# Projecting four of sixteen value tiles in the first stage of a gated attention block on Trainium2

**Profiler page.** How to read it: one execution, slowest core, us unless ns; L and a number is a source line. 1 busy time by engine, 2 the same in 40 slices (tenths; PEclk the granted TensorE clock), 3 DMA queues, 4 the chain that set the end, 5 groups by cost and what they waited for, 6 DMA issues and landing times. The chain is left out here.

```text
span 640.6 us, 8550 instructions; the slowest of 8 cores (634.2 to 640.6 us)
## 1 busy us (share of the span) xinstructions
PE 562.8 (88%) x3238; PEld 379.8 (59%) x3238; DVE 543.9 (85%) x808; ACT 268.9 (42%) x295; POOL 259.6 (41%) x168
## 2 busy tenths in 40 slices
PE   1586599999999999997999988999999799879975
PEld 1353488888888888884567533444444355556642
DVE  2498899999999999997986289999797998999932
ACT  2384232232232322312433111144556498999940
POOL 0168686665766766712111000066568602002100
PEclk9899699999999999997999899998999589999977
DMA  7736365868776857643004200000000200000000
GB/s 206 236 99 137 131 74 92 102 104 89 106 94 95 102 91 100 103 53 82 1 2 100 81 1 1 1 1 1 0 2 2 65 2 2 2 2 1 3 17 16
DMA packets 23906, 38.37 MB, mean 60 GB/s; under 512 B 3541, under 2 KB 8149, under 8 KB 23866
## 3 DMA queue, kind: packets, MB, share of 16 engines
q1 hardware_dynamic: 23866, 37.83, 32.8%
HBM read 37.14 MB, written 0.69 MB: 59 GB/s over the span
## 5 line engine op out<-in xcount | busy, mean ns | idle before, releaser
L515 POOL TENSOR_TENSOR sb_region_c<-sb_region_a,sb_region_b 128x2048 f32<-128x2048 f32 x31 | 116.4, 3754 | 54.2 <-DVE sb_kv_low L613 53.4
L597 PE MATMUL psum<-sb_kv_high,sb_windows_high 128*128 128x512 f32 x320 | 125.7, 393 | 9.0 <-DVE sb_kv_low L613 9.0
L904 PE MATMUL psum<-sb_region_d,sb_region_b 128*128 128x512 f32 x256 | 126.6, 620 | 3.3 <-DVE sb_work L1211 3.3
L551 ACT CAST sb_kv_high<-sb_region_c 128x2048 fp32r<-128x2048 f32 (+1 forms) x35 | 61.5, 1761 | 159.6 <-PE psum L597 147.6
L597 PE MATMUL psum<-sb_kv_low,sb_windows_high 128*128 128x512 f32 x320 | 125.4, 392 | 0.0
L597 PE MATMUL psum<-sb_kv_high,sb_windows_low 128*128 128x512 f32 x320 | 125.4, 392 | 0.0
L1676 DVE TENSOR_SCALAR_CACHE_REDUCE sb_work<-psum,sb_small 128x1024 f32<-128x1024 f32 x64 | 79.6, 1274 | 1.0 <-ACT sb_region_b L1932 0.6
L613 DVE TENSOR_TENSOR sb_kv_low<-sb_region_c,sb_kv_high 128x1792 fp32r<-128x1792 f32 (+1 forms) x34 | 76.9, 2262 | 2.0 <-ACT sb_kv_high L551 1.9
L597 PEld LDWEIGHTS psum<-sb_kv_high,sb_windows_high 128*128 128x128 f32 x320 | 60.7, 190 | 23.1 <-issue 10.2
L649 DVE TENSOR_TENSOR sb_region_c<-psum,sb_turned_ctx 128x2048 f32<-128x2048 f32 x31 | 71.1, 2292 | 2.9
L654 DVE TENSOR_REDUCE sb_region_a<-sb_region_c 128x256 f32<-128x2048 f32 x31 | 70.5, 2273 | 0.0
(11 more groups left out here) (227 smaller groups left out, 837.1 us busy)
## 6 DMA issues: line engine op xcount, KB each, us to landing
sb_windows_high<-k_parts SPq DMA_DIRECT2D x32, 256.0 KB, 5.0
sb_windows_low<-k_parts SPq DMA_DIRECT2D x32, 256.0 KB, 6.2
sb_x<-x SPq DMA_DIRECT2D x4, 1024.0 KB, 13.1
sb_region_c<-ctx SPq DMA_DIRECT2D x16, 256.0 KB, 5.8
sb_turned_ctx<-ctx_turned SPq DMA_DIRECT2D x32, 128.0 KB, 3.3
sb_region_d<-L_xattn_Wkv SPq DMA_DIRECT2D x1, 2048.0 KB, 9.4
sb_keys<-L_ffn_weight SPq DMA_DIRECT2D x1, 1024.0 KB, 6.6
sb_x<-L_ffn_expert_w SPq DMA_DIRECT2D x1, 1024.0 KB
```

Source lines behind the costliest of these rows:

```text
L515: return engine.tensor_tensor(four(m.kv[:, g % 2, :])[:, cbs], v[:, cbs, g, :].unsqueeze(2).to_broadcast(shape), c[:, cbs, g, :].unsqueeze ...
L551: nc.scalar.copy(m.kv_high[:, u, lo * WIDE:hi * WIDE], m.kv[:, u, lo * WIDE:hi * WIDE]).then_inc(kv_high, 1)
L597: last = nc.tensor.matmul(m.psum[:, NC * u + lc, :], weights, rows[:, u, chunk], start=(mc == 0 and n == 0), stop=(mc == lc and n == len(p ...
L904: last = nc.tensor.matmul(out[:, u, :], cT[:, c, t, :], m.w_kv[:, c, column:column + D], start=(c == 0), stop=(c == NC - 1 and n < NT))
```

**Starting point.**

| what | value |
|---|---|
| time, median of 3 runs | 641.94 us (641.52 to 643.64) |
| profiled execution, span of its slowest core | 640.6 us (cores 634.2 to 640.6) |
| TensorE / VectorE busy over the span | 562.8 us (88%) / 543.9 us (85%) |
| first stage | 0 to 64.7 us |
| projection matmuls (L904) | first at 297.2, last at 495.1 us, 256 passes for 128 matmuls |
| 390 to 400 us (values and search) | TensorE 8.68, VectorE 9.58, ScalarE 1.26 us busy of 10 |
| 410 to 420, 430 to 440 us (keys) | VectorE 8.94, 9.55 us busy of 10 |
| one key tile on VectorE (L1197, L1203, L1205, L1211, L1217) | 0.69 + 0.17 + 0.25 + 0.68 + 0.69 us |

**Task.**

```
x = x + tanh(g_xattn[0]) * L0_xattn(layernorm(x), k, fside, ctx, ctx)   # long convolution, 8x8 products, skip term
x = x + tanh(g_ffn[0])   * L0_ffn(layernorm(x), ...)                    # expert choice: top 128 tokens of each of 16 experts
x = x + tanh(g_xattn[1]) * L1_xattn(layernorm(x), ctx, Wq, bq, Wkv, bkv, Wp, bp)
x = x + tanh(g_ffn[1])   * L1_ffn(layernorm(x), weight, bias)           # ternary weights

# inside L1_xattn
kv = (cond @ Wkv + bkv)          # 2048 x 1024: keys in the first 512 columns, values in the last 512
k  = fake_quant(k, per head and token);  v = fake_quant(v, per column over all 2048 tokens)
```

**Modification.** The 1 MB of value weights and the value bias are loaded in the first stage, ahead of the last two blocks of x and of the convolution's filter rows. From loop pass 4 to 15 of that stage TensorE adds one or two parts a pass: four tiles of values, each of four weight matmuls and one that adds the bias; ScalarE copies each out. To make room, context buffers go from 8 to 6, buffers of normalised rows from 4 to 3, PSUM banks for context turns from 3 to 2, and some staging moves to other memory. The filter rows lie over 64 partitions instead of 32. In the third stage only 12 tiles of values are projected (beats 0 to 23), and keys take beats 24 to 55. The routing and the search keep their beats, so that search steps in beats 24 to 31 now share them with keys.

```diff
-C_BUFFERS = 8
+EARLY_TILES = 4
+LATE_TILES = NT - EARLY_TILES
+C_BUFFERS = 6
+XN_BUFFERS = 3
...
-    TURNS = 3
-    X_BANK, C_BANK, SKIP_BANK = 0, TURNS, 2 * TURNS
+    TURNS, C_TURNS = 3, 2
+    X_BANK, C_BANK, SKIP_BANK, VALUE_BANK = 0, TURNS, 2 * TURNS, TURNS + C_TURNS
+
+    FIRST_PART = GROUP
+    PARTS = NC + 1
+
+    def value_parts(t):
+
+        n = t - FIRST_PART
+        if not 0 <= n < 3 * EARLY_TILES:
+            return []
+        return [(n // 3, part) for part in range(2 * (n % 3), min(2 * (n % 3) + 2, PARTS))]
...
             for t in range(GROUP, C_BUFFERS):
                 load_c(t)
+            sp.dma_start(m.w_kv[:, :, D:], io["L1_xattn_Wkv"].rearrange("(c p) n -> p c n", p=P)[:, :, D:]).then_inc(w_v_loaded, 16)
+            sp.dma_start(m.early_bias, io["L1_xattn_bkv"][D:2 * D].unsqueeze(0)).then_inc(w_v_loaded, 16)
             load_x(2)
             load_x(3)
-            sp.dma_start(m.k_rows, io["k_reversed"]).then_inc(k_loaded, 16)
+            sp.dma_start(m.k_rows, halves(io["k_reversed"])).then_inc(k_loaded, 16)
...
+            def project_early(tile, part):
+
+                out = ps[:, VALUE_BANK, :]
+                if part == 0:
+                    if tile == 0:
+                        pe.wait_ge(w_v_loaded, 32)
+                    else:
+
+
+                        pe.wait_ge(early_taken, tile)
+                    pe.wait_ge(cT_taken, tile + 1)
+                if part < NC:
+                    nc.tensor.matmul(out, cT[:, part, tile, :], m.w_kv[:, part, D:], start=(part == 0), stop=False)
+                else:
+                    nc.tensor.matmul(out, m.ones[0:1, :], m.early_bias, start=False, stop=True).then_inc(early_done, 1)
...
             for t in range(NT):
                 turn_x(t)
-                if t + TURNS < NT:
-                    turn_c(t + TURNS)
+                if t + C_TURNS < NT:
+                    turn_c(t + C_TURNS)
                 if t:
                     sum_skip(t - 1)
+                for tile, part in value_parts(t):
+                    project_early(tile, part)
             sum_skip(NT - 1)
...
+            def take_early(tile):
+
+                act.wait_ge(early_done, tile + 1)
+                at = (LATE_TILES + tile) * D
+                nc.scalar.copy(m.region_c[:, at:at + D], ps[:, VALUE_BANK, :]).then_inc(early_taken, 1)
...
-            sp.dma_start(m.w_kv, io["L1_xattn_Wkv"].rearrange("(c p) n -> p c n", p=P)).then_inc(m.w_kv_loaded, 16)
+            sp.dma_start(m.w_kv[:, :, 0:D], io["L1_xattn_Wkv"].rearrange("(c p) n -> p c n", p=P)[:, :, 0:D]).then_inc(m.w_kv_loaded, 16)
...
-    VALUE_BEATS, BEATS = 2 * NT, 4 * NT
+    VALUE_BEATS = 2 * LATE_TILES
+    BEATS = VALUE_BEATS + 2 * NT
...
-    REACH = range(3, VALUE_BEATS + 3, 2)
-    RANGE = REACH[-1]
+    REACH = {**{5 + 4 * i: LATE_TILES + i for i in range(EARLY_TILES)}, **{2 + 2 * (t + 1): t for t in range(LATE_TILES)}}
+    REACHED = sorted(REACH)
+    RANGE = REACHED[-1]
...
+    def ctx_tile(t):
+
+        return (t + EARLY_TILES) % NT
```

More of the change, by code:

```diff
@@ L123, in allocate @@
     m.c_stage = c[:, 0:C_BUFFERS * D].rearrange("p (u n) -> p u n", u=C_BUFFERS)
-    m.xn_stage = c[:, 4096:4096 + GROUP * D].rearrange("p (u n) -> p u n", u=GROUP)
-    m.skip_stage = c[:, 6144:6144 + GROUP * D].rearrange("p (u n) -> p u n", u=GROUP)
+    m.xn_stage = c[:, 3072:3072 + XN_BUFFERS * D].rearrange("p (u n) -> p u n", u=XN_BUFFERS)
+    m.skip_stage = [*(c[:, at:at + D] for at in range(4608, 6144, D)), d[:, 3072:3072 + D]]
     m.norm_stage = c[:, 4096:6144].rearrange("p (u n) -> p u n", u=4)
-    m.xT_stage, m.mix_stage = (c[:, at:at + 1024].rearrange("p (u n) -> p u n", u=2) for at in (6144, 7168))
     m.values = c.rearrange("p (t n) -> p t n", t=NT)
     m.w_kv = d.rearrange("p (c n) -> p c n", c=NC)
-    m.k_rows, *m.k_parts_of_rows = (d[0:NG, i * ROW:(i + 1) * ROW] for i in range(3))
+    m.k_rows, *m.k_parts_of_rows = (d[0:2 * NG, 2 * D * i:2 * D * i + ROW // 2] for i in range(3))
     m.k_parts_of_rows = [t.bitcast(F32R) for t in m.k_parts_of_rows]
+    m.early_bias = m.ternary[0:1, 2:4, :].rearrange("p c n -> p (c n)").bitcast(F32)
     m.n_int = b[:, 0:2048].bitcast(I16).rearrange("p (u n) -> p u n", u=2)
@@ L193, in allocate_later @@
     work = sb("work", [P, 4096])[:]
+    m.xT_stage, m.mix_stage = (work[:, at:at + 1024].rearrange("p (u n) -> p u n", u=2) for at in (0, 1024))
     m.k_work = work[:, 1024:2048].rearrange("p (u n) -> p u n", u=2)
@@ L231, in load_and_transpose @@
     k_loaded = sem("k_loaded")
+    w_v_loaded = sem("value_weights_loaded")
+    early_done = sem("early_values_done")
+    early_taken = sem("early_values_taken")
     k_high_ready = sem("k_high_ready")
@@ L249, in load_and_transpose, with halves @@
     skip_added = sem("skip_added")
+    def halves(rows):
+        return rows.rearrange("g (h n) -> (g h) n", h=2)
     x_dram = io["x"].rearrange("b (s p) d -> p (b s) d", p=P)
@@ L308, in _ @@
                     for part, rows in enumerate(m.k_parts_of_rows):
-                        sp.dma_start(io["k_parts"][part], rows.bitcast(F32)).then_inc(k_stored, 16)
+                        sp.dma_start(halves(io["k_parts"][part]), rows.bitcast(F32)).then_inc(k_stored, 16)
             sp.wait_ge(k_stored, 32)
@@ L341, in skip_product @@
                     dve.wait_ge(skip_added, t - GROUP + 1)
-                nc.vector.scalar_tensor_tensor(m.skip_stage[:, u, :], m.xn_stage[:, u, :], m.skip_w[:, t % NQ:t % NQ + 1],
+                nc.vector.scalar_tensor_tensor(m.skip_stage[t % GROUP], m.xn_stage[:, t % XN_BUFFERS, :], m.skip_w[:, t % NQ:t % NQ + 1],
                                                m.c_stage[:, t % C_BUFFERS, :], ALU.mult, ALU.mult).then_inc(skip_products, 1)
@@ L347, in skip_gate @@
                 dve.wait_ge(skip_sums, t + 1)
-                nc.vector.scalar_tensor_tensor(m.skip_stage[:, t % GROUP, :], ps[:, SKIP_BANK + t % 2, :], m.gates[:, 0:1],
+                nc.vector.scalar_tensor_tensor(m.skip_stage[t % GROUP], ps[:, SKIP_BANK + t % 2, :], m.gates[:, 0:1],
                                                m.c_stage[:, t % C_BUFFERS, :], ALU.mult, ALU.mult).then_inc(skip_ready, 1)
@@ L386, in skip_add @@
                 pool.wait_ge(skip_ready, t + 1)
-                nc.gpsimd.tensor_tensor(m.x[:, t, :], m.x[:, t, :], m.skip_stage[:, t % GROUP, :], ALU.add).then_inc(skip_added, 1)
+                nc.gpsimd.tensor_tensor(m.x[:, t, :], m.x[:, t, :], m.skip_stage[t % GROUP], ALU.add).then_inc(skip_added, 1)
             pool.wait_ge(consts_ready, 2)
@@ L407, in turn_x @@
                     last = nc.tensor.transpose(ps[:, X_BANK + t % TURNS, c * P:(c + 1) * P],
-                                               m.xn_stage[:, t % GROUP, c * P:(c + 1) * P], m.ident[:])
+                                               m.xn_stage[:, t % XN_BUFFERS, c * P:(c + 1) * P], m.ident[:])
                 last.then_inc(xT_done, 1)
@@ L413, in turn_c @@
                 pe.wait_ge(c_loaded[u], 16 * (t // C_BUFFERS + 1))
-                if t >= TURNS:
-                    pe.wait_ge(cT_taken, t - TURNS + 1)
+                if t >= C_TURNS:
+                    pe.wait_ge(cT_taken, t - C_TURNS + 1)
                 for c in range(NC):
-                    last = nc.tensor.transpose(ps[:, C_BANK + t % TURNS, c * P:(c + 1) * P],
+                    last = nc.tensor.transpose(ps[:, C_BANK + t % C_TURNS, c * P:(c + 1) * P],
                                                m.c_stage[:, u, c * P:(c + 1) * P], m.ident[:])
@@ L430, in sum_skip @@
                     pe.wait_ge(skip_ready, t - 1)
-                nc.tensor.matmul(ps[:, SKIP_BANK + t % 2, :], m.same_group[:], m.skip_stage[:, t % GROUP, :],
+                nc.tensor.matmul(ps[:, SKIP_BANK + t % 2, :], m.same_group[:], m.skip_stage[t % GROUP],
                                  start=True, stop=True).then_inc(skip_sums, 1)
+            def project_early(tile, part):
[10 more added lines that the diff above has]
+                    nc.tensor.matmul(out, m.ones[0:1, :], m.early_bias, start=False, stop=True).then_inc(early_done, 1)
             pe.wait_ge(ident_loaded, 16)
             pe.wait_ge(consts_ready, 2)
-            for t in range(TURNS):
+            for t in range(C_TURNS):
                 turn_c(t)
@@ L457, in normalise, with take @@
                     act.wait_ge(rstd_ready, 2 * (t // GROUP + 1))
[L458 to L463, removed]
+                if t >= XN_BUFFERS:
+                    act.wait_ge(xT_done, t - XN_BUFFERS + 1)
+                    act.wait_ge(skip_products, t - XN_BUFFERS + 1)
+                nc.scalar.activation(m.xn_stage[:, t % XN_BUFFERS, :], m.x[:, t, :], ACT.Identity, bias=m.shift[:, t:t + 1],
                                      scale=m.rstd[:, t, :]).then_inc(xn_ready, 1)
-            def take(t, done, rowsT, bank, taken):
+            def take_early(tile):
+                act.wait_ge(early_done, tile + 1)
+                at = (LATE_TILES + tile) * D
```

(44 more changed lines are left out.)

1 line of the change is left out of this document (removed).

**Predicted.** TensorE was taken to bound the first stage and later keys, VectorE the value beats. 641.9 us plus 13 in the first stage minus 9.5 in the third gave about 645 us, range 637 to 651.

**After the run.** Change in run time: +2.2%.

The changed kernel took 657.62 us (median of 4 runs, 656.37 to 704.75) beside 642.79 us (641.52 to 643.91) of the kernel before on the same chip: a ratio of 1.0216, 95% interval 1.0192 to 1.0239, so about 2% slower. Some executions are disturbed on one die, like the one of 704.75 us here, and these are in no ratio and no profile of this document. The profiled execution spans 656.5 us on its slowest core (650.3 to 656.5 over the cores).

A forecast was written before the change was run, and what follows sets the result against it.

The forecast's parts named there:

- the gain of that stage: Third stage: 11 us less on the early beats, minus 1 to 2 us in later keys, a gain of 9 to 10 us.
- small work: Later keys of the third stage: VectorE, at 8.49 of 10, takes over 6 us of it, costing 1 to 2 us.
- this mechanism: First stage: 20 float32 matmuls, 17 us, added to a nearly full TensorE; with filter rows and smaller buffers, +13 us.
- no real gap: First stage from pass 4: TensorE fully occupied by transposes and one 512-column matmul in a pass of 1.73 us.
- pass 4: First-stage loop pass at 36.14 us, from which the prediction counted full TensorE passes of 1.73 us.
- stretch of 28.5 us: First stage, passes 4 to 15 and the tail before the change, 36.14 to 64.67; forecast to become 39.5 us, +11.
- Eight value beats vanish, 20 us: Third stage, value beats: VectorE is full at 2.52 us a search step, so dropping eight beats saves 20 us.
- about 29 us for eight beats, where the same key beats took 20: Beats 24 to 31: search steps share VectorE with about 3.5 key tiles, column range and value scales, costing 9 us.

**Why the prediction missed.**

**The direction was right, the size was not:** 645 us was forecast, range 637 to 651, and the kernel took 657.6. The third stage goes in beats, each of which projects half a tile, and a 15-step search on VectorE runs through the last of the value beats and, since the change, the first of the key beats. The step that failed is the gain of that stage, put at 9 to 10 us; it was 1.1 us from the search to attention, and less than nothing (-0.6) from the stage's first projection on. The worst of it is the price of the small work that moved into the later keys: 1 to 2 us were set down for it, and it cost 5.5.

**The main cause of the slowdown** is that 20 float32 matmuls of 0.86 us were put on a TensorE that had little room. A loop pass of the first stage went from 1.73 to 3.45 us where two were added, and the stage from 64.3 to 78.9 us. With those matmuls alone left out, and everything else of the change kept, the stage took 65.9 us and the kernel 0.9999 times the kernel before (interval 0.9974 to 1.0024). The prediction had this mechanism and sized it at 13 us; it was 14.6. Of these, 13.0 are the matmuls, where it had 11, and 1.6 the loading, the buffers and the copies, where it had 2. Its statement that TensorE had no real gap was too strong: the 1.73 us were a pass without a wait, the average of the passes from 36.14 us on was 2.09, and some 4 of the 17.2 us of added work cost nothing. Its pass 4, at 36.14 us, is pass 5 when counted from 0, so its stretch of 28.5 us is one pass short. The filter rows came 1.9 us later, where 1.5 was forecast.

**Why the third stage gave nothing back.** It projects four tiles less, 16 matmuls or 13.7 us of TensorE. But in the value beats VectorE sets the pace, and what shared beats with the dropped values went to the keys. Cutting 12 of those matmuls (10 us) from the kernel before, in place, made the stretch from the search to attention 1.5 us longer (143.0 to 144.5), as the clock fell. Dropping all 16 together with their beats made it 3.1 us shorter (145.1 to 142.0, with the change's order of work in both): 20.4 us came off the values and 17.4 went onto the keys. Taking 11.1 us off VectorE there, by counts over 16 instead of 256 columns, made it 10.2 us shorter, all of it among the values. With these light counts in both, the four tiles less still bought only 1.7 us (15.9 off, 14.3 on), so the search's counts on VectorE explain little of what the keys lose. The prediction said that VectorE bounds the value beats and so priced the move by beats, which was right in kind. By its terms:

- *"Eight value beats vanish, 20 us"*: 16.8. The pace of a search step among the values went from 2.52 to 2.83 us on average, as the change puts a tile's copy and its running maximum in one beat, and the odd beats are then left with a gap on VectorE. This was in the diff and not in the sum. With the number of early tiles set to 0 and the rest kept, that part took 48.4 us against 44.8.
- *"about 29 us for eight beats, where the same key beats took 20"*: 30.0 against 20.5, right in size. Part of it is waiting rather than work: one of those key tiles took 12.5 us, with 3.2 us of TensorE and 3.6 us of VectorE waiting for each other, where the scales of the values and a search step meet in the same beats, and four projection passes at the lower clock. That tile stayed at 12.1 us when the counts were made light. What it would take with the scales elsewhere was not tried, so its cause is read from the trace and not shown by a run.
- *"takes over 6 us of small work, which costs 1 to 2 us"*: 5.5 us, plus 0.5 up to attention. The prediction read one window in which TensorE was busy 10.00 of 10 us and VectorE 8.49, and took the rest of VectorE's time as room. The reading holds for a key tile without extra work: 4.90 us in both kernels, with TensorE full and VectorE busy 3.5 to 4.8. But the extra work did not spread over such tiles. The choice of the tokens after the search and their weights came as a lump from the fourth key tile on, and the fifth and sixth took 8.8 and 6.0 us with VectorE busy 8.02 and 5.69. Before, this work had lain beside the first two key tiles, which have no transposes yet; with the number of early tiles at 0 it does so again, and the fifth and sixth tile take 6.4 and 5.0 us. The step that failed is thus the overlap: an average of idle time was taken as room for work that comes in a lump. This is the costliest of the misses. That VectorE set the time of these two tiles is read from its busy time; no run left this work out.
- Beats 0 to 16 took 1.2 us more (68.6 to 69.8), which the sum left out; VectorE has 1.5 us more work in them (47.73 to 49.19), as the maxima of the early tiles are taken there.

Together: 14.6 + 1.2 - 1.1 = 14.7 us, against 14.8 us between the two medians of the times. The search itself gave up less VectorE work than it seemed: of everything that a value beat did there, only four tile copies of 0.69 us left the kernel, and eight search steps of 1.9 us went into the key beats.

**The clock.** It was not in the prediction. From the first key tile to the fifth and to the ninth the granted clock was 0.89 and 0.88, against 1.00 and 0.94. That this is a part of the third stage's loss is seen in the third key tile, where four passes after a wait of 3.2 us took 3.76 us instead of 1.96; how much of the 9.5 and 5.5 us it is was not isolated. The Trainium skill, "TensorE: Matmul & The Clock Gate", section "What's actually happening", has the throttled state as the default, which activity releases. Here both levels are seen, and the two kernels that had less TensorE work beside each search step had a lower clock in place of 1.00: 0.79 with 12 matmuls cut, 0.61 with two search steps a beat.

What stays open: whether the change would pay with the running maximum back in its own beat and the value scales outside the search. From the search to attention 5.1 us of VectorE's busy time left. If the time followed VectorE's there, some 5 us would be had, and the first stage costs 14.6; this is an estimate and was not measured.

**What to carry to other kernels.**

Price a move by the engine that sets the pace at each end, and ask where the work goes that shared beats with the piece that leaves. Here 20.4 us came off the values and 17.4 went onto the keys, and 17.2 us of matmuls put on a nearly full TensorE cost 13.0. Read the pace from the average of the passes and not from one without a wait. Idle time spread over many tiles is no room for work that falls on a few of them at once. A busier TensorE may keep its clock: before cutting its work in a chain that another engine paces, see what the granted clock does.

**What the runs showed of the hardware.**

- Less work lowered the clock, and with it the pace of a chain that TensorE did not bound: with 12 of 128 projection matmuls left out in place, the granted clock under the search was 0.79 instead of 1.00, the small three-column sums took 0.59 us instead of 0.25 to 0.38, ten projection passes after the search took 7.47 us where twelve had taken 5.40, and the search to the first key took 46.8 us instead of 44.8. With two search steps a beat the clock was 0.61.
- GpSimd's add of a tile (128x512) took 1.26 us alone and 1.71 us where a two-input product of VectorE was under way at its start. In the changed kernel's first stage:

```profile
63.54 0.74 DVE L364 SCALAR_TENSOR_TENSOR sb_region_c<-sb_region_c,sb_skip_w 128x512 f32<-128x512 f32 x1
63.70 1.71 POOL L409 TENSOR_TENSOR sb_x<-sb_x,sb_region_c 128x512 f32<-128x512 f32 x1 [2.37 <-DVE sb_region_c L370]
...
73.73 1.26 POOL L409 TENSOR_TENSOR sb_x<-sb_x,sb_region_c 128x512 f32<-128x512 f32 x1 [1.93 <-DVE sb_region_c L370]
```

The product ends at 64.28 and the add at 65.41, 1.13 us after it, so the add seems to have got going about when the product was done. The Trainium skill, "SBUF — State Buffer", section "SBUF: two separate sides", describes the port pair of the two engines as an exclusive lock, for which the later instruction blocks; the numbers agree. The same is seen the other way round in the key phase, where a VectorE instruction of 0.17 us on 16 columns took up to 1.18 us and ended within 0.03 us of a GpSimd instruction that had started 0.01 us before it:

```profile
476.15 1.16 POOL L923 TENSOR_TENSOR sb_work<-sb_work 128x512 f32<-128x512 f32 x1 [0.64 <-ACT sb_work L1409]
476.16 1.18 DVE L1261 TENSOR_SCALAR sb_work<-sb_work 128x16 f32<-128x16 f32 x1
```
